# A recommendation tower: PSUM banks, one-hot comparison and order of the gathered groups changed

## What was changed

Until the last table, the tables and groups take four PSUM banks in turn: the two of `turned_ps` and the two of `flipped_ps`, which is used only later; after it, the two of `turned_ps`. VectorE compares the first three blocks of a table by one tensor_tensor over 3x512 elements a partition, whose second operand, the row numbers, is a broadcast column in PSUM (`prod_ps`, copied there once at the start); the other four of its blocks keep their tensor_scalar. In the order, group 10 now stands behind the last table, next to group 11, and groups 12 to 15 move: group 12 stands behind the packing of chunk 0, 13 behind that of chunk 1, 14 behind layer 1 of chunk 1, 15 where it was.

```diff
--- before.py
+++ after.py
@@ -32,8 +32,8 @@
 
 
 ORDER = (
-    "wwgwwgwwgwwgwwgwwgwwgwwgwwgwwgwwgwwg"
-    "ffffpffTf1fpg2fTf31gffp2gT31gffffp2T3123"
+    "wwgwwgwwgwwgwwgwwgwwgwwgwwgwwgwwwwgg"
+    "ffffpgffTf1fpg2fTf31gffp2T31gffffp2T3123"
 )
 STEPS = {"w": "whole", "g": "group", "f": "fill", "p": "pack", "T": "tiles", "1": "layer1", "2": "layer2",
          "3": "layer3"}
@@ -91,6 +91,7 @@
     assert HALF == T2 == 2 and NF <= QUAD and NF % 2 == 1
 
     ACT_BLOCKS = 1
+    JOINT = 3
     DVE_BLOCKS = BLOCKS - ACT_BLOCKS
 
     HALVES = [list(range(h * BLOCKS // 2, (h + 1) * BLOCKS // 2)) for h in range(2)]
@@ -110,7 +111,9 @@
         return [n for n in range(len(GROUPS)) if GROUPS[n][0] == c]
 
     turn_at = {t: n for n, t in enumerate(turns)}
-
+    LAST_WHOLE = turn_at["whole", WHOLE - 1]
+    WIDE_BANKS = 4
+    bank_at = [n % (WIDE_BANKS if n <= LAST_WHOLE else 2) for n in range(len(turns))]
 
     fills = [(step, x) for step, x in plan if step in ("fill", "tiles")]
     fill_at = {t: n for n, t in enumerate(fills)}
@@ -151,7 +154,8 @@
 
         turned_ps = [psum(f"turned_ps{i}", [P, TG, P]) for i in range(2)]
 
-        flipped_ps = [psum(f"flipped_ps{i}", [P, B]) for i in range(2)]
+        flipped_ps = [psum(f"flipped_ps{i}", [P, TG, P]) for i in range(2)]
+        turn_banks = turned_ps + flipped_ps
         SPLIT_J = 11
         DVE_PLACES = [x for x in PLACES if x[0] < SPLIT_J]
         ACT_PLACES = [x for x in PLACES if x[0] >= SPLIT_J]
@@ -161,9 +165,11 @@
 
 
 
+        row_ps = prod_ps[0][:, 3, 0:BLOCKS]
+
         def flip_ps(c, i):
 
-            return mlp_ps[i][:].rearrange("p a b -> p (a b)") if c == 0 else flipped_ps[i][:]
+            return (mlp_ps if c == 0 else flipped_ps)[i][:].rearrange("p a b -> p (a b)")
 
 
         def mlp_bank(c, i):
@@ -188,6 +194,7 @@
         minus_row_no_ready = sem("minus_row_no_ready")
         prod_ps_zero = sem("prod_ps_zero")
         gathered = [sem(f"gathered_c{c}_s{first}") for c, first, _ in GROUPS]
+        rows_placed = sem("rows_placed")
         hi_made = sem("hi_made")
         lo_made = sem("lo_made")
         distance_made = sem("distance_made")
@@ -230,7 +237,7 @@
 
         def dve_turns(n):
 
-            return n > turn_at["whole", WHOLE - 1] and (len(turns) - n) % 2 == 1
+            return n > LAST_WHOLE and (len(turns) - n) % 2 == 1
 
         def wait_turns(eng, n):
 
@@ -242,7 +249,7 @@
 
             c, first, end = GROUPS[n]
             return copy(rows_t[:, c, :, first:end],
-                        turned_ps[turn_at["group", n] % 2][:, 0:end - first, :].rearrange("d f b -> d b f"))
+                        turn_banks[bank_at[turn_at["group", n]]][:, 0:end - first, :].rearrange("d f b -> d b f"))
 
         def bank_free(eng, step, x):
 
@@ -307,10 +314,10 @@
         @block.tensor
         def _(pe):
             def turn_bank(n):
-                if n >= 2:
-
-                    wait_turns(pe, n - 2)
-                return turned_ps[n % 2]
+                users = [m for m in range(n) if bank_at[m] == bank_at[n]]
+                if users:
+                    wait_turns(pe, users[-1])
+                return turn_banks[bank_at[n]]
 
             def whole(x):
 
@@ -479,6 +486,9 @@
             for ps in prod_ps:
                 nc.vector.memset(ps[:], 0.0).then_inc(prod_ps_zero, 1)
             dve.wait_ge(row_no_ready, 1)
+            dve.wait_ge(prod_ps_zero, 2)
+            nc.vector.tensor_copy(row_ps, row_no[:]).then_inc(rows_placed, 1)
+            dve.wait_ge(rows_placed, 1)
 
             def rest(k):
 
@@ -492,8 +502,13 @@
             def onehots(k, h):
                 dve.wait_ge(ids_wide_in[k], 16)
 
+                if h == 0:
+                    shape = [TP, JOINT, B]
+                    nc.vector.tensor_tensor(onehot[:, k % PARTBUFS, 0:JOINT, :],
+                                            ids_wide[:, k % TABLEBUFS, :].unsqueeze(1).to_broadcast(shape),
+                                            row_ps[:, 0:JOINT].unsqueeze(2).to_broadcast(shape), ALU.is_equal)
                 for b in HALVES[h]:
-                    if b < DVE_BLOCKS:
+                    if JOINT <= b < DVE_BLOCKS:
                         last = nc.vector.tensor_scalar(onehot[:, k % PARTBUFS, b, :], ids_wide[:, k % TABLEBUFS, :],
                                                        row_no[:, b:b + 1], None, ALU.is_equal)
                 last.then_inc(dve_onehot, 1)
@@ -531,7 +546,7 @@
                 if h == 1:
                     act.wait_ge(product_done, 2 * (k + 1))
                     nc.scalar.copy(rows_t[:, :, :, k].rearrange("d c b -> d (c b)"),
-                                   turned_ps[turn_at["whole", k] % 2][:].rearrange("d a b -> d (a b)")[:, 0:B]
+                                   turn_banks[bank_at[turn_at["whole", k]]][:].rearrange("d a b -> d (a b)")[:, 0:B]
                                    ).then_inc(act_turned, 1)
 
             def group(n):
```

## What the kernel has to compute

```python
e = jnp.stack([tbl_0[ids[:, 0]], tbl_1[ids[:, 1]], ..., tbl_26[ids[:, 26]]], axis=1)   # (512, 27, 128)
dot = jnp.einsum('bnd,bmd->bnm', e, e)                 # all pairs of the 27 embeddings
z = dot.reshape(512, 27 * 27)[:, [i * 27 + j for j in range(1, 27) for i in range(j)]]   # 351 pairs
h = jnp.concatenate([z, dense_ctx], axis=1)            # (512, 367)
h = jnp.maximum(h @ W_top1 + b_top1, 0.0)              # 512
h = jnp.maximum(h @ W_top2 + b_top2, 0.0)              # 256
y = h @ W_top3                                         # (512, 1)
```

## The kernel as it stood

| | |
|---|---|
| median of 3 runs | 129.02 us (127.28 to 131.39) |
| profiled execution, its time / its span | 129.01 us / 127.1 us |
| TensorE busy | 96.0 us, 75% of the span |
| VectorE busy | 65.7 us, 52% |
| ScalarE busy | 62.2 us, 49% |
| GpSimd busy | 71.1 us, 56% |
| mean granted TensorE clock | 0.96 |
| TensorE idle for a copy of a table's PSUM bank | 8.6 us in 10 waits, longest 2.2 |
| TensorE idle for a gathered group | 3.1 us in 3 waits, longest 2.4 |

### Its profile

One profiled execution on the slowest core, in us unless ns is written; L12 is line 12 of the kernel. 1 busy time (PEld: TensorE's weight loads), 2 busy tenths in 40 slices (PEclk: granted clock), 3 DMA queues, 4 the chain that ended last, 5 costly groups with the idle time before them and its releaser, 6 DMA issues.

```text
span 127.1 us, 3458 instructions
## 1 busy us (share of the span) xinstructions
PE 96.0 (75%) x1464; PEld 78.3 (62%) x1464; DVE 65.7 (52%) x153; ACT 62.2 (49%) x127; POOL 71.1 (56%) x67
## 2 busy tenths in 40 slices
PE   0059397939797977978879778549998998739992
PEld 0038285637585765856757657439987987639780
DVE  3399897836665969769580011161161562315120
ACT  4275987547478595685950531131253171204211
POOL 3888888888787888879787778787500000000000
PEclk9999999995999999999999999995899999985999
DMA  1999998999393720111112212121200000000000
GB/s 54 284 355 385 395 381 284 395 350 330 93 225 123 259 79 23 41 41 41 41 44 59 58 50 64 49 61 48 67 0 5 5 0 5 5 0 5 0 0 1
DMA packets 7424, 14.96 MB, mean 118 GB/s; under 512 B 2481, under 2 KB 2993, under 8 KB 7410
## 3 DMA queue, kind: packets, MB, share of 16 engines
q1 hardware_dynamic: 5490, 10.82, 25.0%
q0 software_dynamic: 1920, 3.94, 10.6%
HBM read 14.75 MB, written 0.00 MB: 116 GB/s over the span
## 4 chain that ended last, share of the span: by engine, by line
PE 60%; POOL 12%; ACT 10%; issue 10%; DMA 6%; DVE 1%; ACTq 0%; DVEq 0%
PE turned_ps L328 29%; POOL rows L301 12%; PE prod_ps L354 9%; ACT rows_t L533 8%; PE mlp_ps_dve L380 5%; DMA rows<-in_tbl,ids_sb 5%; PE mlp_ps_act L380 3%; PE mlp_ps_dve L392 3%; PE mlp_ps_act L392 2%; PE turned_ps L380 2%; PE turned_ps L341 2%; DMA ids_sb<-in_ids 1%; PE turned_ps L392 1%; PE mlp_ps_dve L400 1%; DVE prods L415 1%
## 5 line engine op out<-in xcount | busy, mean ns | idle before, releaser
L301 POOL DMA_INDIRECT rows<-in_tbl,ids_sb x60 | 70.3, 1172 | 19.1 <-issue 18.0
L328 PE MATMUL turned_ps<-onehot,table_hi 128*128 128x512 f32 x96 | 28.9, 425 | 16.4 <-ACT rows_t L533 8.6
L497 DVE TENSOR_SCALAR onehot<-ids_wide,row_no 128x512 fp32r<-128x512 int32 x84 | 34.4, 480 | 3.4 <-DMA ids_wide<-in_ids_whole 3.4
L328 PEld LDWEIGHTS turned_ps<-onehot,table_hi 128*128 128x128 f32 x96 | 18.3, 200 | 22.2 <-ACT rows_t L533 10.9
L328 PE MATMUL turned_ps<-onehot,table_lo 128*128 128x512 f32 x96 | 27.4, 409 | 0.0
L533 ACT COPY rows_t<-turned_ps 128x512 f32<-128x512 f32 x12 | 14.1, 1177 | 20.1 <-PE turned_ps L328 20.1
L328 PEld LDWEIGHTS turned_ps<-onehot,table_lo 128*128 128x128 f32 x96 | 19.1, 199 | 4.5 <-DVE table_lo L489 0.2
L489 DVE TENSOR_TENSOR table_lo<-table_sb,table_hi 128x1024 fp32r<-128x1024 f32 x12 | 14.7, 1223 | 13.0 <-ACT table_hi L547 13.0
L354 PE MATMUL prod_ps<-rows_t 128*26 128x26 f32 x1024 | 12.7, 194 | 7.8 <-issue 5.9
L354 PEld LDWEIGHTS prod_ps<-rows_t 128*26 128x26 f32 x1024 | 10.9, 105 | 10.2 <-issue 7.3
L547 ACT CAST table_hi<-table_sb 128x1024 fp32r<-128x1024 f32 x12 | 12.6, 1047 | 2.5 <-DMA table_sb<-in_tbl 2.5
(11 more groups left out here) (43 smaller groups left out, 63.6 us busy)
## 6 DMA issues: line engine op xcount, KB each, us to landing
table_sb<-in_tbl SPq DMA_DIRECT2D x12, 512.0 KB, 7.3
ids_wide<-in_ids_whole SPq DMA_DIRECT2D x12, 256.0 KB, 6.2
rows<-in_tbl,ids_sb POOLq DMA_INDIRECT x60, 3.5
w_sb<-in_w SPq DMA_DIRECT2D x1, 768.0 KB, 7.5
w_sb<-in_w SPq DMA_DIRECT2D x1, 512.0 KB, 7.6
packed<-in_dense SPq DMA_DIRECT2D x1, 32.0 KB, 7.9
ids_sb<-in_ids SPq DMA_DIRECT2D x1, 30.0 KB, 1.7
w_sb<-in_w SPq DMA_DIRECT2D x1, 1.0 KB, 7.6
```

The source lines that it names most:

```text
L301: nc.gpsimd.indirect_dma_start(out=rows[:, c % ROWBUFS, slot - WHOLE, :], out_offset=None, in_=tables[slot][:, :], in_offset=bass.Indirect ...
L328: last = nc.tensor.matmul(ps[:].rearrange("d a b -> d (a b)")[:, 0:B], part[:, k % PARTBUFS, b * P:(b + 1) * P], onehot[:, k % PARTBUFS, b ...
L497: last = nc.vector.tensor_scalar(onehot[:, k % PARTBUFS, b, :], ids_wide[:, k % TABLEBUFS, :], row_no[:, b:b + 1], None, ALU.is_equal)
```

## On the chip

The kernel now needs 4.7% less time.

The changed kernel takes 122.23 us at the median (121.40 to 122.74), the kernel before 129.42 us beside it (127.28 to 131.39). The ratio of the compared runs is 0.953, with a 95% interval of 0.939 to 0.968: faster. It leaves out slow runs, those more than 1.5% above the fastest of their kernel; the quotient of the medians is 0.944. The profiled execution took 121.99 us, with a span of 120.2 us against 127.1.

The account below looks back on a forecast made before the run. It took VectorE, 4.7 us a table, and GpSimd, about 5 us a group, to bound the table stage; first products near 71 us instead of 76.4, the rest unchanged, sum 5 to 6 us off: 123.5 us, range 120.0 to 127.5.

Parts of the forecast that it names:

- The copy leaves the chain, and the gathers take over: Table stage: four banks take ScalarE's 1.18 us copy off the chain; GpSimd then also paces it, about 5 us a group.
- The table's own time on TensorE: Table stage: TensorE alone would need about 4.4 us a table, 0.8 us less, some 7 us over nine tables.
- VectorE: Table stage: joint comparison 1.8 us where three scalar ones cost 1.25, so 4.7 us of VectorE work a table.
- GpSimd is freed: Gather issues: joint form removes about half the interference from scalar comparisons; a group's issues about 5 us, not 5.5.
- Start of the products near 71 us, and group 12 about in time: End of table stage: first products near 71 us, not 76.4; group 12, moved forward to TensorE's packing idle, arrives about in time.
- What follows stays as long: From the first products to the end: the time stays as long as before, no gain.

## Looking back

### Why the prediction was right

The forecast was 123.5 us, 120.0 to 127.5, and the time is 122.23 us.

**Main cause.** While tables and groups occupied TensorE, it was held by two things of nearly the same pace: ScalarE's copy of the only free PSUM bank (8.6 us of waits) and the gathered groups, whose issues GpSimd could not make faster. The change takes the copy off the chain, makes the issues somewhat faster and lets the last tables run without a group between them. With all of it the first products begin at 71.3 us instead of 76.4: 5.1 of the 6.9 us by which the profiled span is shorter. Without the joint comparison it took 125.7 us, with two banks 124.3, with the old order 124.0, against 122.2 with all three and 129.4 with none. By these medians the parts are worth 3.5, 2.0 and 1.8 us; by the fastest run of each (123.4, 123.0 and 123.3 us against 121.4) they are worth 2.0, 1.6 and 1.9. Each part counts, but which is worth most is not shown.

**The copy leaves the chain, and the gathers take over: right.** With the four banks alone the kernel took 126.4 us: the 8.6 us of bank waits went, and the waits for gathered groups rose from 3.1 us to 9.6. The table's own time on TensorE was put too high, though: 4.4 us with its group's transposes, where undisturbed tables of the changed kernel take 4.1.

**VectorE: right in kind, a little too high.** The joint comparison was put at 1.8 us and takes 1.75; a table was put at 4.7 us and takes 4.4, since neighbouring instructions overlap by some 0.1 us. VectorE is full in the stage but does not end it: with all seven blocks compared jointly it needs 5.0 us a table and sets the pace, and that kernel is not clearly faster (121.5 us).

**GpSimd is freed: right in direction, wrong in most of its ground and in its size.** The forecast blamed the scalar comparisons and wanted half of the interference removed, 5 us for a group's issues instead of 5.5. The time that issues take above their 0.945 us fell from 13.6 to 10.3 us, a quarter, and from the 12th issue to the 38th a group takes 5.6 us instead of 5.9. Most of the time above 0.945 us, 8.9 of the 13.6, belongs to issues that begin while VectorE computes `table_lo`, with both operands in SBUF; scalar comparisons have 4.4. A joint comparison with its row numbers in PSUM holds an issue by no more than 0.12 us. That it is the operand and not the single instruction was shown by moving the row numbers to SBUF: the comparison kept its 1.75 us, issues that began in it were held 0.51 to 0.66 us, single issues took up to 5.2 us, and the kernel 140.95 us, slower than before by a tenth. The Trainium skill says on the page "SBUF — State Buffer", section "Who interferes with whom", that a VectorE instruction with two SBUF inputs contends with a GpSimd instruction that reads SBUF, and that one with at most one SBUF input, outside its 2-port modes, does not. The holds of the joint comparison agree with it: 0.51 to 0.66 us with both inputs in SBUF, at most 0.12 with one.

**Start of the products near 71 us, and group 12 about in time: right, the first in part by luck.** They start at 71.3 us, and group 12 lands at 75.8 us, 0.5 us ahead of its transposes. Up to the third group, at 27.4 us, nothing was won: its last issue began 1.7 us earlier, yet it landed only 0.2 us earlier, with the DMA share at 1.0 from table loads. The whole gain of the stage is in the nine tables after it. There the groups land every 4.9 us, near the 5 us that the forecast had, though their issues take 5.6: the third group landed 7.4 us after its last issue began, and group 9 only 2.9 us after. The forecast did not have that compensation.

**"What follows stays as long": wrong by 1.8 us.** In the profiled executions the kernel before takes 50.7 us from the first products to the end, the changed one 48.9; the forecast had no gain here, and without it the time would have been about 124. The part of it that the traces show is TensorE's granted clock. The kernel before (windows: length, PE busy, clock, DMA share, GB/s):

```profile
86.00:90.00 4.00, 4.00 (x80) 0.57 0.21 53
...
114.00:117.00 3.00, 3.00 (x58) 0.50 0.02 5
```

and the changed one:

```profile
76.00:79.00 3.00, 3.00 (x127) 0.54 0.28 71
...
104.00:120.00 16.00, 10.46 (x234) 1.00 0.01 2
```

In the kernel before two stretches run at or near the lower level of 1.2 GHz, behind waits of TensorE of 1.8 and 2.0 us, and both fall on dense layers: 12 matmuls of layer 1 take 2.93 us where the changed kernel takes 1.60, 8 of layer 2 2.08 instead of 1.16. The changed kernel has one such stretch there, behind a wait of 1.16 us, and it falls on group 12 and on products. That the change removed the second one for good is not shown: a wait of 2.25 us in the changed kernel was followed by full clock.

### What to carry to other kernels

When a wait is taken off the chain, ask which engine's pace lies just below: here taking off the bank wait of 8.6 us alone gave less than 3 us (126.4 us against 129.1 beside it), because the gathers came little faster. While GpSimd issues gathers, look at what VectorE runs at the moment an issue begins: with the small operand of one comparison in PSUM the kernel took 122 us, with it in SBUF 141 us. And stop where the next engine is full: with all blocks compared jointly the last gather before the final tables was issued another 9 us earlier, but the first products came only 1.2 us earlier, since VectorE then set the pace.

### What the hardware showed that was not expected

- An issue of an indirect DMA that begins under back-to-back VectorE instructions with their operands in SBUF may wait through several of them, and not just to the end of the one that runs: one took 4.88 us, against 0.945 undisturbed.
- The same kernel's time moves with TensorE's mean granted clock: with two banks 123.0 to 123.3 us at 1.00, 125.3 to 125.4 at 0.972; the kernel before 125.2 at 0.986 and 127.1 to 128.9 at 0.973. In the profile at 1.00 no wait of TensorE's in the stage was longer than 2.1 us behind the first; in the changed kernel a wait of 3.7 us for a group was followed by a stretch of 4 us at 0.57. The length of a wait alone does not tell: behind the tables one of 1.16 us was followed by such a stretch, and one of 2.25 us was not.
